# Two graph layers on 8 cores: bias rows by one fp32r product, another form of the scores' constant, key biases on ScalarE, another wait and another order

## What was changed

- Bias rows: the three layer-0 rows and the value-bias row come as one array of 4 rows x 512 columns, loaded twice into a cleared tile (rows 0 to 3 and 32 to 35). ScalarE casts it to fp32r, VectorE subtracts for the low rows, and one fp32r matmul with ones sums all of it into the bank. Two fp32 products did that before.
- Scores' constant: VectorE multiplies the two score vectors by the bias column, one fp32 product with ones (4 columns) sums it, and a reduction and one `tensor_scalar` finish it. Two products of 128 columns did that before.
- The copies of the key biases and of the last two transposed graphs go from VectorE to ScalarE.
- `scores(g)` waits for the `y2` of its own bank only.
- The low parts of wz, w1 and xt(0) and, for one of two rings, of the value weights go from GpSimd to VectorE, that of w0 and those of two pairs' `alpha` from VectorE to GpSimd.
- The DMA order and the order of every engine are new.

```diff
             sp.dma_start(wv0t_raw[:], Wv0t).then_inc(ld_wv0t, 16)
             load_xt(0)
+            load_xt(1)
             sp.dma_start(wz_raw[:, :, 0:D], Wk0[2]).then_inc(ld_wz, 16)
-            load_xt(1)
+            load_adjt(1)
             load_adjt(0)
+            sp.dma_start(wq1_raw[:], Wq1).then_inc(ld_wq, 16)
             sp.dma_start(w1_raw[:], Wk0[1]).then_inc(ld_w1, 16)
             sp.dma_start(wk1_raw[:, :, 0:D], Wk1).then_inc(ld_wk, 16)
-            sp.dma_start(wq1_raw[:], Wq1).then_inc(ld_wq, 16)
             sp.dma_start(w0_raw[:], Wk0[0]).then_inc(ld_w0, 16)
-            load_adjt(1)
+            sp.dma_start(bqk_rows[:], bqk1_rows).then_inc(ld_attention, 16)
+            sp.dma_start(wkt_raw[:], Wk1t).then_inc(ld_attention, 16)
+            load_xt(2)
             load_x(0)
-            load_xt(2)
-            sp.dma_start(wkt_raw[:], Wk1t).then_inc(ld_attention, 16)
+            sp.dma_start(v_raw[:, :, 0:D], Wv1t).then_inc(ld_v, 16)
             load_x(1)
-            sp.dma_start(bqk_rows[:], bqk1_rows).then_inc(ld_attention, 16)
             load_adjt(2)
             load_xt(3)
-            sp.dma_start(v_raw[:, :, 0:D], Wv1t).then_inc(ld_v, 16)
+            load_x(3)
+            load_adjt(3)
             load_x(2)
-            load_adjt(3)
-            load_x(3)
...
-            act.dma_start(bk_rows[:], bk0_rows).then_inc(ld_biases, 16)
-            act.dma_start(bv_row[:], bv1_row).then_inc(ld_biases, 16)
+            act.wait_ge(rows_cleared, 1)
+            for first in (0, LOW_ROWS):
+                act.dma_start(rows_raw[first:first + BIAS_ROWS], bias_rows).then_inc(ld_biases, 16)
...
+            def bias_hi():
+                act.wait_ge(ld_biases, 32)
+                nc.scalar.copy(rows_parts[:], rows_raw[:]).then_inc(bias_hi_set, 1)
...
+            def plain_x1t(g):
+                act.wait_ge(last_x1t_mm, g + 1 - LAST)
+                nc.scalar.copy(x1t_raw[:, g - LAST], last_of(g)).then_inc(last_x1t_set[g], 1)
...
+            def k_bias_(g):
+                if g < LAST:
+                    act.wait_ge(vs_mm, g + 1)
+                else:
+                    act.wait_ge(values_mm, g + 1 - LAST)
+                nc.scalar.copy(k_bias[:, g:g + 1], values_of(g, D + 1, D + 2)).then_inc(k_bias_set, 1)
...
-            high_x(0); first_s_columns(); high_wz(); leaky(0); high_x(1); high_z(0); exp_(0); high_z(1); biases()
-            high_a(0); s_columns(2); high_w1(); s_columns(3); high_z(2); leaky(1); high_z(3); exp_(1); high_w0()
-            scale_u(1); high_a(1); high_u(0); high_u(1); high_x(2); scale_u(3); high_u(2); plain_m(); high_u(3)
-            high_x(3); x1_(1); s_columns(4); high_z(4); high_m(); s_columns(5); high_x1t(0); high_z(5); leaky(2)
...
-            high_x1t(2); e_score_(2); e_score_(3); e_c_(2); e_c_(3); plain_v(3); plain_v(2); high_g(2); x1_(6)
-            e_c_(4); e_score_(4); e_score_(5); e_c_(5); plain_g(6); y_out_(0); e_score_(6); e_c_(6); y_out_(1)
-            plain_g(7); plain_v(6); e_score_(7); e_c_(7); plain_v(7); y_out_(2); y_out_(3); y_out_(4); y_out_(5)
+            high_x(0); bias_hi(); high_x(1); first_s_columns(); high_wz(); leaky(0); biases(); exp_(0); high_z(0)
+            high_a(0); high_z(1); high_w1(); s_columns(2); s_columns(3); high_z(2); leaky(1); exp_(1); high_a(1)
+            high_w0(); high_u(0); high_z(3); high_u(1); scale_u(2); high_x(2); high_x(3); high_u(2); plain_m()
+            high_u(3); s_columns(4); x1_(1); high_m(); s_columns(5); high_x1t(0); high_z(4); high_z(5); leaky(2)
...
+            e_c_(4); e_c_(5); plain_v(4); e_score_(5); plain_g(6); plain_v(5); plain_x1t(7); y_out_(0); y_out_(1)
+            y_out_(2); k_bias_(6); e_c_(6); e_score_(6); plain_g(7); plain_v(6); k_bias_(7); e_score_(7); e_c_(7)
+            plain_v(7); y_out_(3); y_out_(4); y_out_(5)
...
+                nc.vector.tensor_tensor(s_parts[:], cols[:, :, 0:2], cols[:, :, 2:3].to_broadcast([128, C, 2]),
+                                        ALU.mult).then_inc(s_parts_set, 1)
                 nc.vector.tensor_copy(wk1_raw[:, :, D:D + 1], cols[:, :, 3:4]).then_inc(bk_set, 1)
                 dve.wait_ge(s_setup_mm, 1)
                 nc.vector.tensor_copy(score_w[:], s_setup[:, :, 0]).then_inc(score_w_set, 1)
                 dve.wait_ge(score_w_set, 1)
                 nc.vector.tensor_copy(wz_raw[:, :, D:D + 2], score_w[:]).then_inc(w_cols_set, 1)
 
+            def bias_lo():
+                dve.wait_ge(bias_hi_set, 1)
+                low = slice(LOW_ROWS, ROWS)
+                nc.vector.tensor_tensor(rows_parts[low], rows_raw[low], rows_parts[low].bitcast(F32),
+                                        ALU.subtract).then_inc(bias_lo_set, 1)
+
             def score_constants():
                 dve.wait_ge(s_bias_mm, 1)
-                nc.vector.tensor_copy(s_parts[:], s_bias[:, 0]).then_inc(s_const_set, 1)
+                nc.vector.tensor_reduce(s_const[:], s_bias, mybir.AxisListType.X, ALU.add).then_inc(s_const_set, 1)
                 dve.wait_ge(s_const_set, 1)
-                nc.vector.scalar_tensor_tensor(out=s_const[:], in0=s_parts[:, 0:1], scalar=cols[:, 0, 4:5],
-                                               in1=s_parts[:, 1:2], op0=ALU.add, op1=ALU.add).then_inc(s_const_set, 1)
-                dve.wait_ge(s_const_set, 2)
-                nc.vector.tensor_scalar(s_half[:], s_const[:], 0.5, None, ALU.mult).then_inc(s_const_set, 1)
-
-            def low_w0():
-                dve.wait_ge(w0_hi_set, 1)
-                nc.vector.tensor_tensor(w0_lo[:], w0_raw[:], w0_hi[:].bitcast(F32), ALU.subtract).then_inc(w0_lo_set, 1)
+                nc.vector.tensor_scalar(s_half[:], s_const[:], cols[:, 0, 4:5], 0.5, ALU.add, ALU.mult).then_inc(s_const_set, 1)
...
-            score_columns(); score_constants(); low_x(1); alpha_(0); low_z(0); low_a(0); low_z(1); row_sum_(0)
-            row_inv_(0); row_sum_(1); scale_u(0); row_inv_(1); low_z(2); low_z(3); alpha_(1); low_w0(); low_a(1)
-            low_u(0); low_u(1); row_sum_(2); scale_h(0); attention_columns(); row_inv_(2); scale_h(1); row_sum_(3)
-            scale_u(2); row_inv_(3); y1_(0); stats1_(0); y1_(1); stats1_(1); mean1(0); mean1(1); low_u(2); low_u(3)
...
-            stats2_(4); y2_(5); k_bias_(7); stats2_(5); den_(6); mean2(4); den_inv_(6); w_(7); o_scale_(6); mean2(5)
-            shift2(2); y2_(6); den_(7); shift2(3); den_inv_(7); stats2_(6); shift2(4); o_scale_(7); y2_(7)
-            shift2(5); mean2(6); stats2_(7); mean2(7); y_out_(6); y_out_(7)
+            low_x(0); score_columns(); score_constants(); bias_lo(); low_x(1); low_wz(); alpha_(0); low_z(0)
+            low_a(0); low_z(1); row_sum_(0); low_w1(); row_inv_(0); row_sum_(1); scale_u(0); row_inv_(1); alpha_(1)
+            scale_u(1); low_z(2); low_a(1); low_u(0); low_z(3); row_sum_(2); low_u(1); attention_columns()
+            scale_h(0); row_sum_(3); row_inv_(2); row_inv_(3); scale_h(1); scale_u(3); y1_(0); stats1_(0); y1_(1)
...
+            mean2(4); shift2(3); y2_(5); stats2_(5); mean2(5); den_(6); shift2(4); den_inv_(6); w_(7); o_scale_(6)
+            y2_(6); den_(7); den_inv_(7); stats2_(6); o_scale_(7); shift2(5); y2_(7); mean2(6); stats2_(7); mean2(7)
+            y_out_(6); y_out_(7)
...
-                plain_product(s_bias, [cols[:, o, 2:3].to_broadcast([128, 128]) for o in range(C)],
-                              aw).then_inc(s_bias_mm, 1)
+
+                pe.wait_ge(consts_set, 1)
+                pe.wait_ge(s_parts_set, 1)
+                mm(s_bias, ones_col[:].to_broadcast([128, 128]), s_parts[:].rearrange("p c k -> p (c k)"), start=True,
+                   stop=True, skip_group_check=True).then_inc(s_bias_mm, 1)
 
             def bias_products():
-                pe.wait_ge(ld_biases, 32)
-                pe.wait_ge(consts_set, 1)
-                mm(b_setup[:, 0], ones_col[0:3].to_broadcast([3, 128]), bk_rows[:], start=True, stop=True,
-                   skip_group_check=True)
-                mm(b_setup[:, 1], ones_col[0:1].to_broadcast([1, 128]), bv_row[:], start=True, stop=True,
+                pe.wait_ge(bias_lo_set, 1)
+                pe.wait_ge(ones_set, 2)
+                mm(b_setup.rearrange("p b d -> p (b d)"), ones_r[0:ROWS].to_broadcast([ROWS, 128]),
+                   rows_parts[:].rearrange("p b d -> p (b d)"), start=True, stop=True,
                    skip_group_check=True).then_inc(bias_mm, 1)
...
-                if g == LAST:
-                    pe.wait_ge(y2_set, GRAPHS - LAYER0_BANKS)
+                pe.wait_ge(y2_set, g + 1 - LAYER0_BANKS)
...
             warm_up(8); score_weights(); score_bias(); first_scores(); bias_products(); spread_s(0); z_(0); z_(1)
             z_(2); z_(3); az(0); az(1); spread_s(1); m_products(); u_x(0); u_x(1); az(2); au(0); az(3); au(1)
-            h_x(0); h_x(1); u_x(2); u_x(3); z_(4); au(2); z_(5); au(3); x1_transposes(0); h_x(2); spread_s(2)
```

(135 more changed lines are left out.)

## The program it belongs to

```python
def reference(x, adj, ...):                    # x (64, 128, 256), adj (64, 128, 128), fp32
    # layer 0
    Xw = x @ Wv + bv                           # only through its two score columns
    sj, si = Xw @ aw[:256, 0], Xw @ aw[256:, 0]
    e = leaky_relu(sj[:, None, :] + si[:, :, None] + ab[0], 0.2)
    A = adj * exp(e)
    T = A / (sum(A, -1) + 1e-12)
    H = relu(x @ Wk[0] + bk[0] + (T @ x) @ Wk[1] + bk[1] + (T @ T @ x) @ Wk[2] + bk[2])
    x = layernorm(x + H)
    # layer 1
    q, k, v = x @ Wq.T + bq, x @ Wk1.T + bk1, x @ Wv1.T + bv1
    W = adj * exp(q @ k.T)
    return layernorm(x + (W / sum(W, 2)) @ v)
```

## Where the time went without the edit

| | before |
|---|---|
| median of 3 runs | 65.42 us |
| lowest, highest | 65.2, 69.86 us |
| the profiled execution, its own time | 65.23 us |
| its span on the slowest core (page) | 63.1 us |
| spans of the 8 cores | 62.4 to 63.1 us |
| busy: PE, PEld | 55.8 us (88%), 50.1 us (79%) |
| busy: DVE, ACT, POOL | 46.0 us (73%), 35.6 us (56%), 27.5 us (44%) |

### Profiler output for the unedited kernel

One profiled execution on the slowest core, in us unless ns is written; L12 is line 12 of the kernel. 1 busy time (PEld: TensorE's weight loads), 2 busy tenths in 40 slices (PEclk: granted clock), 3 DMA queues, 4 the chain that ended last, 5 costly groups with the idle time before them and its releaser, 6 DMA issues. The chain is left out here.

```text
span 63.1 us, 1202 instructions; the slowest of 8 cores (62.4 to 63.1 us)
## 1 busy us (share of the span) xinstructions
PE 55.8 (88%) x376; PEld 50.1 (79%) x376; DVE 46.0 (73%) x185; ACT 35.6 (56%) x95; POOL 27.5 (44%) x42
## 2 busy tenths in 40 slices
PE   4999999899999999999999999999999994996000
PEld 1349976898999999999999999999989964973000
DVE  2010503768989798899897999986799988789850
ACT  0623069969742799794876903753551171757800
POOL 4005243071059878239600096530218446549430
PEclk9999999999999999999999999999999999999995
DMA  0687999999973000000000000000000002020463
GB/s 0 183 169 248 274 307 308 312 309 345 307 262 146 10 0 0 0 5 0 10 0 0 0 0 0 0 0 0 0 0 10 0 0 83 0 83 5 161 225 113
DMA packets 4718, 6.11 MB, mean 97 GB/s; under 512 B 612, under 2 KB 2920, under 8 KB 4712
## 3 DMA queue, kind: packets, MB, share of 16 engines
q1 hardware_dynamic: 4560, 6.03, 30.3%
q10 hardware_dynamic: 152, 0.01, 0.3%
HBM read 4.99 MB, written 1.05 MB: 96 GB/s over the span
## 5 line engine op out<-in xcount | busy, mean ns | idle before, releaser
L669 PE MATMUL layer<-w_hi,xt_hi 128*128 128x256 f32 x32 | 9.9, 311 | 0.0
L669 PE MATMUL layer<-w_lo,xt_hi 128*128 128x256 f32 x32 | 8.9, 280 | 0.0
L669 PE MATMUL layer<-w_hi,xt_lo 128*128 128x256 f32 x32 | 8.9, 279 | 0.0
L280 POOL TENSOR_TENSOR xt_lo<-xt_in,xt_hi 128x512 fp32r<-128x512 f32 x3 | 4.0, 1319 | 8.1 <-ACT xt_hi L355 8.1
L304 POOL TENSOR_TENSOR rstd<-mean_var,minus_half 128x1 f32<-128x1 f32 x8 | 4.5, 560 | 4.7 <-DVE mean_var L628 4.7
L669 PEld LDWEIGHTS layer<-w_hi,xt_hi 128*128 128x128 f32 x32 | 6.0, 188 | 0.3
L296 POOL TENSOR_TENSOR x_in<-x,bias_all 128x256 f32<-128x256 f32 x8 | 5.9, 741 | 0.7 <-ACT x L400 0.7
L669 PEld LDWEIGHTS layer<-w_lo,xt_hi 128*128 128x128 f32 x32 | 6.0, 189 | 0.1
L669 PEld LDWEIGHTS layer<-w_hi,xt_lo 128*128 128x128 f32 x32 | 6.0, 188 | 0.0
L275 POOL TENSOR_TENSOR gv_lo<-v_raw,gv_hi 128x516 fp32r<-128x516 f32 x2 | 2.4, 1210 | 7.5 <-ACT gv_hi L351 7.5
L685 PE MATMUL vo_banks<-ones_bf 128*128 128x512 bf16 x8 | 3.6, 631 | 0.9 <-DVE ones_bf L449 0.9
(11 more groups left out here) (163 smaller groups left out, 192.2 us busy)
## 6 DMA issues: line engine op xcount, KB each, us to landing
xt_in<-in_xt SPq DMA_DIRECT2D x4, 256.0 KB, 6.4
x_in<-in_x SPq DMA_DIRECT2D x4, 256.0 KB, 8.3
out<-y_all SPq DMA_DIRECT2D x8, 128.0 KB, 1.7
adjt_in<-in_adjt SPq DMA_DIRECT2D x4, 128.0 KB, 7.5
w_raw<-in_Wk SPq DMA_DIRECT2D x2, 256.0 KB, 6.3
wv0t_raw<-in_Wv0t SPq DMA_DIRECT2D x1, 256.0 KB, 3.2
wz_raw<-in_Wk SPq DMA_DIRECT2D x1, 256.0 KB, 5.4
wk_raw<-in_Wk SPq DMA_DIRECT2D x1, 256.0 KB, 6.6
```

Of the source, the lines that this page charges most:

```text
L280: nc.gpsimd.tensor_tensor(xt_lo[:, p], xt_in[:, p], xt_hi[:, p].bitcast(F32), ALU.subtract).then_inc(xt_lo_set[p], 1)
L669: last = mm(to, s, m, start=start and n == 0, stop=n == len(terms) - 1, skip_group_check=True)
```

## Measured

Change in run time: +1.3%.

The changed kernel takes 66.31 us (median of 4 runs) against 65.31 us for the kernel before (median of 4), measured beside it: 1.0 us slower. The ratio is 1.0131, with a 95% interval of 1.0068 to 1.0195; it rests on two runs after (66.24 and 66.01 us) and three before. The forecast was 64.0 us with a range of 62.8 to 65.6. Ratios and the times given for experiments leave out runs in which some core was slowed for most of the run, as happens with the kernel before too; where only one or two runs remain, that is said.

What follows compares the result with a forecast made beforehand. TensorE was taken to bound the kernel nearly everywhere, at a granted clock of 1.00. 65.42 - 0.5 (setup) - 0.8 (end) = 64.1, with 0.1 more for a lighter VectorE 64.0 us; range 62.8 to 65.6 us.

Steps and rivals of the forecast that it cites:

- Setup would gain 0.5 us: Setup stage: shorter constant and bias products and an earlier second xt save about 0.8 us together, 0.5 us of it counted.
- The end would gain 0.8 us: End: graph 6's scores no longer wait 0.79 us for another bank's y2, VectorE loses copies; 0.8 us counted.
- The lighter VectorE at the end might give 0.1 us more: End: VectorE, nearly full, loses key biases and two copies to ScalarE; perhaps 0.1 us more.
- The strongest way to the other side: Packed stretch: reductions ahead of the first x1 and GpSimd low parts cause waits; 2 us lost, 66.8 us; slower: 0.13.

## Looking back

### Why the prediction was wrong

**Main cause: TensorE's clock in the setup stage.** The new bias and constant products take 1.7 to 2.1 us of dense fp32 matmuls out of setup and put two short ones in their place that wait for VectorE. On some cores the granted clock then falls to 0.50 (1.2 of 2.4 GHz) for about 3 us; on two cores of the profiled run it rose late instead, as the lengths of their matmuls show (what brings this late rise is open, see below). Either way the work ahead of the first split product runs at the lower rate; the eight z matmuls, for one, take up to 3.4 us where 1.9 would do. The slowest core of the profiled run, one of the two with a late rise, reached its first split product at 13.48 us, against 11.20 before, and lost 2.3 us there. In two other runs, of 66.37 and 66.01 us, the slowest cores had mean clocks of 0.932 and 0.933, as fallen cores have. Put alone into the kernel before, the new products made it 3.1% slower (ratio 1.0313, interval 1.0261 to 1.0365): in its profile the clock fell on six of eight cores, which ended at 63.8 to 64.9 us, while the two others ended at 62.3 and 62.7 us. Together with the gain of the changed wait (below), this 2.0 us gives the measured time: 65.3 + 2.0 - 1.0 = 66.3 us. With six idle-filling matmuls added to the changed kernel it took 64.07 us in place of 66.31, with more work and no core's clock down in its profile. With the old products put back into the changed kernel it took 64.93 and 65.44 us; no core's clock went down in the profile of the first, but two cores of the second have mean clocks of 0.949 and 0.953, so the new orders may leave some falls of their own. These last times are of one or two runs.

The Trainium skill, "TensorE: Matmul & The Clock Gate", Part 1, says that the throttled state is the default and that activity releases it; the granted clock of 0.50 behind thinned-out work here agrees. Under "Seeing it yourself" the same page of the Trainium skill warns that the events in the trace can be unreliable; this case agrees, as two cores have a record of 1.00 while their z matmuls take 3.41 and 3.40 us, where a core with a record of 0.50 takes 3.29.

**Setup would gain 0.5 us.** This is the step that failed. The savings it counted, from a shorter constant product, a shorter bias product and an earlier second xt, are there on cores that keep the clock: of the cores whose score weights ran alike (from 4.32 us, for 1.92 us), one started the first split product at 11.01 us before and three at 9.95 to 10.30 us after. But the slowest core went from 11.20 to 13.48 us, a loss of 2.3 us in place of the gain. The prediction took durations at full clock and removed matmuls as if nothing hung on their presence. It read a clock of 1.00 from 20 to 30 us and never asked what held it there between 4 and 10 us, where TensorE's work was to become thin. And it let the bias product start whenever TensorE was free, though it now stood behind a load, a cast on ScalarE and a subtraction on VectorE: TensorE idled for it up to 0.92 us in the changed kernel, and up to 1.05 us with the new products alone.

**The end would gain 0.8 us.** Right in mechanism and a little low. Letting the scores of the last two graphs wait only for the y2 that frees their own bank, alone in the kernel before, gave 1.04 us (64.32 against 65.36 us, two runs).

**The lighter VectorE at the end might give 0.1 us more.** Not seen: from the first split product to the end, the kernel with that wait alone takes 50.7 to 51.1 us and the fully changed one, on cores at full clock there, 50.7 to 51.0 us. Moving the small copies to ScalarE, together with the new orders, bought nothing that is seen.

**The strongest way to the other side was to be waits of TensorE in the packed stretch, 2 us lost and a time of 66.8 us.** It did not come about; the same two ranges say so. That the measured 66.31 lies near this 66.8 is luck, and the 66.8 is no sum either: 64.0 and 2 are 66.0. The loss came from a stretch in which only savings had been counted. A hazard of that kind does lie in the new order, but in setup: ScalarE waits for the load of w1 ahead of the score columns. It held TensorE for up to 1.45 us with the old products put back, and not at all in the profiled run of the changed kernel.

**Open.** How much thinning the clock bears was not measured. With the old products TensorE idled 1.07 us on one core and kept its clock; with the new ones 0.75 us went with a fall. With fewer filling matmuls (two behind the score weights, two behind the first scores) one core fell after a wait of 0.47 us and another kept its clock after 0.83. What makes the clock rise late on two cores is open as well, and that the new products cause it is not shown: with them alone in the kernel before no core rose late. The 0.6 us of waiting for the score columns behind the warm-up is not enough by itself, as two cores waited 0.95 and 0.94 us there with the old products put back, and one 0.69 us in the kernel before with the changed wait, all without a late rise.

### What to carry to other kernels

Before matmuls are taken out of a stage in which TensorE has little else to do, look at what stands in their place: useless or slow matmuls may be what keeps the clock, and a removal is safe only if the rest still follows closely. Compare the spans of all cores and the length of one and the same matmul on each; where a change makes some cores 2 us faster and others 1 us slower, as here, look for a changed clock before a changed amount of work. And when a change has several parts, time the smallest alone: here one line of waiting gave 1.04 us, and all the rest together cost 2.

### What the runs showed of the hardware that was not expected

- A fully busy TensorE can fall to the lower clock: in the changed kernel with two filling matmuls behind the score weights and two behind the first scores, one core was busy for all of the microsecond from 8 to 9 us, and the granted clock from 9 to 12 us was 0.51; its idle 0.47 us lay before 6.94 us.
- Granted clock and matmul length can disagree: on cores 4 and 6 of the changed kernel the record shows 1.00 from 6 to 13 us, while the eight z matmuls took 3.41 and 3.40 us against 1.89 to 1.97 us on the three cores at full clock. The mean clock of these two slowest cores, 0.977, was among the highest of the eight.
- Eight cores with one program and no traffic between them spread over 3.5 us (60.7 to 64.2 us), nearly all of it made in the first 13.5 us.
